# Order of stores on the queue, of the low part of hT on VectorE, and of the power among A+I on GpSimd

### What does this kernel compute?

```python
h = maximum(layernorm(x), 0)
q, k, v = h @ Wq.T + bq, h @ Wk.T + bk, h @ Wv.T + bv
p = adj * exp(q @ k.T)
x1 = x + (p / p.sum(axis=2)) @ v

h1 = maximum(layernorm(x1), 0)
A = adj + I                                  # "A+I" or hat
d = A.sum(-1) ** -0.5
y = x1 + (A * d[:, :, None] * d[:, None, :]) @ (h1 @ W + b)
```

### What does the change do?

The stores of y are issued one step later in the program, behind the transfers of adj, h, x and xb and ahead of the block loads of hT; the last graph's stores stand behind the loop. Both halves of the low part of hT come directly behind x1, ahead of the statistics of x1; the first half of the layer output takes the place between the statistics. GpSimd's A+I waits for the low part of hT instead of sd, and the power for x1 stands between the second pass of A+I and its low part. The transpose of dn stands behind the score bias.

```diff
@@ SyncE @@
                     sp.dma_start(xb[:], x_this.rearrange("(t p d) -> p t d", p=P, d=D)).then_inc(xb_loaded, 16)
+                if prev and older:
+                    for t in range(NT):
+                        sp.wait_ge(y_ready[t], this - 2)
+                        sp.dma_start(out[this - 3, t * P:(t + 1) * P, :], y[:, t, :]).then_inc(stored, 16)
                 if prev and ahead:
                     sp.wait_ge(h_stored, (this - 1) * 16)
...
                     load_blocks(sp, adj_next)
-                if prev:
-                    for t in range(NT):
-                        sp.wait_ge(y_ready[t], this - 1)
-                        sp.dma_start(out[this - 2, t * P:(t + 1) * P, :], y[:, t, :]).then_inc(stored, 16)
 
             steps(sp, step)
+            for t in range(NT):
+                sp.wait_ge(y_ready[t], B)
+                sp.dma_start(out[B - 1, t * P:(t + 1) * P, :], y[:, t, :]).then_inc(stored, 16)
             sp.wait_ge(stored, B * 16 * NT)
@@ GpSimd @@
                     pool.wait_ge(p_lo_ready[1], this - 1)
-                    pool.wait_ge(sd_ready, this - 1)
+                    if main:
+                        pool.wait_ge(ht_lo_ready[1], this)
                     if older:
                         pool.wait_ge(z_done[1], this - 2)
                     pool.tensor_tensor(hat_hi[:], adjt[:], eye[:], ALU.add).then_inc(hat_hi_ready, 1)
                     pool.tensor_tensor(hat[:], adjt[:], eye[:], ALU.add).then_inc(hat_ready, 1)
+
+                    pool.wait_ge(ve_1_done, this - 1)
+                    pool.tensor_tensor(rs_1[:], ve_1[:], minus_half[:], ALU.pow).then_inc(rs_1_done, 1)
                     pool.wait_ge(hat_ready, this - 1)
                     pool.tensor_tensor(hat_lo[:], hat[:], hat_hi[:].bitcast(fp32), ALU.subtract).then_inc(hat_lo_ready, 1)
-
-                    pool.wait_ge(ve_1_done, this - 1)
-                    pool.tensor_tensor(rs_1[:], ve_1[:], minus_half[:], ALU.pow).then_inc(rs_1_done, 1)
@@ VectorE @@
                         transpose_adjacency(this, prev)
-                        turn_dn(this, prev)
                         if ahead:
                             score_bias(this + 1)
+                        turn_dn(this, prev)
...
-                    norm_1(this, lambda: ht_low(0, this + 1, turned[0]) if ahead else None)
-                if main and ahead:
-                    ht_low(1, this + 1, turned[1])
-                if prev and ahead:
-                    layer_out(0, this - 1, d)
-                if main:
+                    if ahead:
+                        ht_low(0, this + 1, turned[0])
+                        ht_low(1, this + 1, turned[1])
+                    norm_1(this, lambda: layer_out(0, this - 1, d) if prev and ahead else None)
                     scale_1(this)
                 if prev and ahead:
                     layer_out(1, this - 1, d)
```

### What did one profiled run look like?

One profiled execution on the slowest core, in us unless ns is written; L12 is line 12 of the kernel. 1 busy time (PEld: TensorE's weight loads), 2 busy tenths in 40 slices (PEclk: granted clock), 3 DMA queues, 4 the chain that ended last, 5 costly groups with the idle time before them and its releaser, 6 DMA issues.

```text
span 1828.9 us, 33179 instructions
## 1 busy us (share of the span) xinstructions
PE 1693.3 (93%) x10828; PEld 1522.4 (83%) x10828; DVE 1448.5 (79%) x3349; ACT 759.9 (42%) x1546; POOL 580.0 (32%) x586
## 2 busy tenths in 40 slices
PE   7899999999999999999999999999999999989998
PEld 5788888888888888888888888888888888878887
DVE  5877878778888878778888878778787787777875
ACT  3434344444444444444444444444444443444432
POOL 1323323333333333333233233233233332332332
PEclk9899999999999999999999999999999999999999
DMA  5344354354454453453543543543544534435441
GB/s 169 94 118 129 86 143 127 88 135 109 115 137 112 110 135 103 121 133 94 132 135 92 132 129 91 138 124 91 142 118 99 135 107 117 129 86 140 107 101 50
DMA packets 494413, 212.63 MB, mean 116 GB/s; under 512 B 402496, under 2 KB 427072, under 8 KB 494400
## 3 DMA queue, kind: packets, MB, share of 16 engines
q1 hardware_dynamic: 492480, 210.89, 44.3%
q10 hardware_dynamic: 1920, 1.58, 0.3%
HBM read 146.28 MB, written 66.13 MB: 116 GB/s over the span
## 4 chain that ended last, share of the span: by engine, by line
issue 42%; DVE 35%; POOL 10%; PE 6%; ACT 4%; DMA 1%; POOLq 1%; SPq 0%; DVEq 0%; ACTq 0%
DVE ht_lo L514 6%; DVE late L532 5%; DVE late L564 5%; POOL xb L291 5%; DVE late L629 5%; DVE w_in L638 3%; DVE st L539 3%; DVE ht L499 2%; POOL rs_x L298 2%; POOL dn_wide L285 2%; DVE z_lo L521 2%; ACT z_hi L378 2%; ACT p_hi L374 2%; PE ps L685 2%; PE ps L687 2%
## 5 line engine op out<-in xcount | busy, mean ns | idle before, releaser
L291 POOL TENSOR_TENSOR xb<-xb,bv_row 128x512 f32<-128x512 f32 x128 | 163.4, 1298 | 557.8 <-DMA xb<-in_x_dram 557.8
L685 PE MATMUL ps<-ht_hi,m_hi 128*128 128x256 f32 x1024 | 295.1, 288 | 43.7 <-DVE ht_lo L514 42.9
L686 PE MATMUL ps<-ht_lo,m_hi 128*128 128x256 f32 x1024 | 290.7, 284 | 0.0
L687 PE MATMUL ps<-ht_hi,m_lo 128*128 128x256 f32 x1024 | 290.7, 284 | 0.0
L685 PEld LDWEIGHTS ps<-ht_hi,m_hi 128*128 128x128 f32 x1024 | 197.1, 192 | 67.2 <-issue 65.9
L270 POOL TENSOR_TENSOR hat_hi<-adjt,eye 128x512 fp32r<-128x512 f32 x64 | 83.5, 1304 | 454.6 <-DVE sd L643 454.6
L685 PE MATMUL ps<-v_hi,p_hi 128*128 128x258 f32 (+1 forms) x512 | 155.4, 303 | 73.6 <-DVE p_lo L624 73.4
L347 ACT ACTIVATE late<-late,nb,sc 128x512 f32<-128x512 f32 x128 | 103.5, 808 | 281.7 <-DVE nb L555 281.7
L685 PE MATMUL ps<-w_hi,z_hi 128*128 128x512 f32 x512 | 202.8, 396 | 1.5 <-DVE z_lo L521 1.5
L477 DVE BATCH_NORM_STATS2 st_x<-x_in 128x6 f32<-128x512 f32 x128 | 82.3, 685 | 152.4 <-DMA x_in<-in_x_dram 152.4
L687 PE MATMUL ps<-w_hi,z_lo 128*128 128x512 f32 x512 | 202.3, 395 | 0.0
(11 more groups left out here) (109 smaller groups left out, 4578.9 us busy)
## 6 DMA issues: line engine op xcount, KB each, us to landing
x_in<-in_x_dram SPq DMA_DIRECT2D x64, 512.0 KB, 6.3
xb<-in_x_dram SPq DMA_DIRECT2D x64, 512.0 KB, 7.3
out_dram<-late SPq DMA_DIRECT2D x128, 256.0 KB, 2.0
h_scratch<-h SPq DMA_DIRECT2D x62, 512.0 KB, 3.9
h_blocks<-h_scratch SPq DMA_DIRECT2D x248, 128.0 KB, 4.1
adj_in<-in_adj_dram SPq DMA_DIRECT2D x64, 256.0 KB, 2.9
adj_blocks<-in_adj_dram SPq DMA_DIRECT2D x256, 64.0 KB, 2.5
dn_row<-dn_scratch SPq DMA_DIRECT2D x64, 128.0 KB, 2.9
```

The costliest lines, as they stand in the source:

```text
L291: last = pool.tensor_tensor(xb[:, t, :], xb[:, t, :], bv_row[:], ALU.add)
L685: pe.matmul(dst, a_hi[:, c, cols], b_hi[:, c, :], start=(c == 0), stop=False)
L686: pe.matmul(dst, a_hi[:, c, cols], b_lo[:, c, :], start=False, stop=False)
L687: last = pe.matmul(dst, a_lo[:, c, cols], b_hi[:, c, :], start=False, stop=(c == chunks - 1))
```

### How fast was the old version?

| what | value |
|---|---|
| median of 3 runs | 1831.78 us (1828.65 to 1835.75) |
| profiled execution, its span | 1830.71 us, 1828.9 us |
| granted TensorE clock | 0.99 of full speed |
| PE (matmul) busy | 1693.3 us, 93% |
| DVE (VectorE) busy | 1448.5 us, 79% |
| ACT (ScalarE) busy | 759.9 us, 42% |
| POOL (GpSimd) busy | 580.0 us, 32% |

### What happened to the run time?

Faster: a run takes 6.5% less time than it did.

The kernel after takes 1710.93 us (median of 10 runs, 1709.11 to 1712.4) against 1830.21 us (10 runs, 1817.99 to 1835.75) for the kernel before: a ratio of 0.9353, 95% interval 0.933 to 0.9376. That is 119 us, or 1.95 us for each of about 61 steps.

A forecast was written before the change was run, and what follows sets the result against it. The prediction took TensorE as the bound, almost always fed except for waits on the low parts of p (73.4 us) and hT (42.9 us). It summed 1832 - 42.9 - about 74 = 1715 us, range 1693 to 1755.

The forecast's parts named there:

- The time, 1715 us: Whole kernel: 1832 less 42.9 less about 74 us, range 1693 to 1755; faster by over 0.5% given 0.9.
- the split: TensorE's two waits: 42.9 us ended by moving the low part of hT, most of 73.4 us by earlier loads.
- The wait for p (73.4 us): TensorE before the attention output: x_in's earlier load lets VectorE reach p earlier, so most of 73.4 us goes.
- That x_in is issued some 6 us earlier and so ends its wait: SyncE's queue: x_in, no longer behind y, issued some 6 us earlier; VectorE's 2.77 us idle before its statistics goes.
- The 42.9 us that TensorE waited for the low part of hT: Before the next graph's first product: low part directly behind x1, done near 916.4, before needed at about 918.3; 42.9 us go.
- The cost of the new order to VectorE, 1 to 2 us of the 3.7 us returned: VectorE: about 1 us waiting for x1's power, plus possible stretching of h1's low part; x_in and hT return about 3.7.
- The ways to a slower kernel, late block loads of hT or the power delaying VectorE too long: hT block loads land late, or power delays VectorE over 2 us beyond 3.7 returned: about 1850 us; slower given 0.05.

### Why was the prediction right, and which part of its sum was not?

**The main cause.** Before the change, SyncE's queue held adj, the store of h, x_in and xb behind the stores of y, so a loop ran from y over these transfers to the statistics of the next x (from x_in) and their power on GpSimd (behind x + bias, from xb), to p, to x1 and to the next y. It took 27.73 us in the step read (8.95 from y to x_in, 13.23 to x1, 5.55 to the next y), while TensorE needs 25.94. The change takes the transfers out from behind y, and TensorE sets the pace: 25.92 us a step after, in the mean from y to y. With the queue part of the change alone the kernel took 1709.31 us; with the VectorE and GpSimd part alone 1905.59 us, both beside 1815.43 us for the kernel before. The whole change takes 1710.93 us, so the VectorE and GpSimd part brought nothing beyond the queue's.

**The time, 1715 us, was right.** It was 1832 us less the 116.3 us that TensorE waited for p and for the low part of hT, on the reading that nothing else was left to lose. Both waits went (2.8 and 2.5 us are left) and the kernel gained 119 us. TensorE being 98% busy bears out that this was the bound. The sum of the two waits is the same however it is split between causes; that it came true does not bear out the split, which was wrong, as the step on the low part of hT shows.

**The wait for p (73.4 us) ends because the loads no longer wait for y: right.** With the queue part alone it is 2.0 us. The statistics of x start without idle time, where VectorE had waited 152.4 us in all for x_in. The prediction named x_in alone; VectorE had also waited 89.1 us for the power rs_x, which came behind x + bias and so behind xb, and in the step read xb was the later of the two.

**That x_in is issued some 6 us earlier and so ends its wait: too narrow.** It is issued earlier (1.30 us behind x1 instead of 7.94), but this is not needed. With x_in and xb left behind y, and only adj and the store of h moved ahead, the kernel took 1709.38 us: x_in then follows y by 0.70 us instead of 2.39 and lands in 3.8 us instead of 6.3, with 0.75 MB less just ahead of it. With x_in behind y and the block loads of hT, and xb ahead of y, it took 1709.05 us. By the rows each takes more out of the loop than the 1.8 us that it had over TensorE's step (about 4 us in the first, an estimated 2.1 in the second), and what is cut beyond that is hidden behind TensorE. How much of it is the earlier issue and how much the quicker landing was not separated, nor adj from the store of h.

**The 42.9 us that TensorE waited for the low part of hT, credited to its new place behind x1: wrong.** That was the step that failed. The sum treated two waits of one engine as two costs with two cures. With the queue part alone, and the low part of hT in its old place, its first half still 1.62 us long beside A+I, the wait fell to 16.3 us and the time to 1709.31 us: what had delayed VectorE before x1 delayed the low part of hT as well. The new place, with the rest of the VectorE and GpSimd part and the queue as before, does end that wait (2.5 us are left), and the kernel is 90.2 us slower, because sc, the scale of the second normalisation, waits 0.88 us for its power and then takes 1.17 us instead of 0.16, and y comes 6.98 us behind x1 instead of 5.55. On the loop, that is 1.43 us a step by the rows and 1.48 by the time.

**The cost of the new order to VectorE, 1 to 2 us of the 3.7 us returned: too small, and without effect.** From x1 to y it is 1.43 us more, although the low part of hT in it is 1.0 us shorter; a half of the score bias grew from 0.75 to 1.78 us and the low part of h1 from 1.29 to 2.24. Together that is 3.4 us a step, or 4.4 without what the low part of hT gave back. VectorE had the room once its waits for x_in and rs_x were gone. The room is now used up: with A+I set to run beside the low part of hT again, VectorE's busy time was 36.6 us higher and the kernel took 1748.09 us, 37 us more.

**The ways to a slower kernel, late block loads of hT or the power delaying VectorE too long, did not come.** The block loads are issued at 914.75 behind both halves of y, land in a median 3.0 us, and no wait for them shows; the wait for the power is 0.88 us a step. The price put on these ways, about 1850 us, does not follow from the delay named with it: 2 us a step more would be about 122 us over 61 steps. What a longer VectorE costs while the loads still stand behind y was measured at 1905.59 us.

### What carries over to other kernels?

In a pipelined loop, follow each wait until it closes on itself: here a store's wait in an in-order queue stood between one graph's output and another graph's input, and the length of that loop, not any one engine, was the step. Two waits of the same engine that hang on one such loop are not two gains to be added cause by cause; one cure ends both, and a cure of the second alone can lengthen the loop. Once the loop is below the busiest engine's step, more of the same buys nothing, and the parts of a change have to be run alone to see which one paid.

### What did the runs show of the hardware?

A VectorE operation on 128x2 elements (sc) took 0.16 us in the kernel before and 1.17 us in the kernel after, where it starts beside a GpSimd pass of 128x512 elements:

```profile
911.15 0.70 POOL L278 TENSOR_TENSOR rs<-ve,minus_half 128x2 f32<-128x2 f32 x1
911.82 1.29 POOL L280 TENSOR_TENSOR hat_lo<-hat,hat_hi 128x512 fp32r<-128x512 f32 x1
```

The pass ends at 913.11 and sc at 913.12, which reads as sc held until the pass had ended; all 64 of its kind take 1.15 to 1.18 us. The Trainium skill, "SBUF — State Buffer", section "SBUF: two separate sides", says that a VectorE operation with two SBUF inputs and a GpSimd operation that reads SBUF take one shared port pair as a lock: whichever starts first has it for its whole instruction, and the other blocks. The trace agrees: the pass starts 0.13 us ahead of sc, and the two ends are 0.01 us apart. In the kernel after the power is thus there at 911.85, and what needs it ends only with the pass behind the power.

The time of the same 512 KB load of x_in depends on where it stands among the queue's other transfers. Its median is 6.3 us in the kernel before, close behind the stores of y, adj and the store of h; 4.7 us in the kernel after, close behind adj and the store of h but ahead of the stores of y; and 3.8 us where it follows the stores of y and the other two had gone 5.5 us or more ahead of it. Which of the transfers costs it how much was not separated.
